# Constants in three groups, seven banks and another order for the products ahead of the first scan of a time mix

### What is the reference?

```python
xa = _ln(x, ln1_w, ln1_b)
sx = jnp.concatenate([state[:, 1:2] - xa[:, :1], xa[:, :-1] - xa[:, 1:]], axis=1)
xxx = jnp.tanh((xa + sx * maa_x) @ maa_w1).reshape(b, l, 5, DM)
xxx = jnp.einsum('blfd,fde->blfe', xxx, maa_w2)
xm = xa[:, :, None] + sx[:, :, None] * (maa_stack + xxx)
xk, xw, xv, xr, xg = (xm[:, :, j] for j in range(5))
w = jnp.exp(-jnp.exp(time_decay + jnp.tanh(xw @ td_w1) @ td_w2)).reshape(b, l, h, s_)
r = (xr @ Wr.T).reshape(b, l, h, s_)
k = (xk @ Wk.T).reshape(b, l, h, s_)
v = (xv @ Wv.T).reshape(b, l, h, s_)
g = jax.nn.silu(xg @ Wg.T)
...
def step(s, rkvw):
    r_t, k_t, v_t, w_t = rkvw
    a = k_t[..., :, None] * v_t[..., None, :]
    out = jnp.einsum('bhi,bhij->bhj', r_t, u * a + s)
    s = a + w_t[..., :, None] * s
    return (s, out)
```

### Which lines change?

The constants are loaded in three groups with a semaphore each: what the norm needs, what the five mixes and the decay need, and the rest. VectorE begins its moments without waiting for constants; ScalarE rounds the weights of the mixes behind the norm. The copies of `maa_w2` come in five loads in place of fifteen. The products ahead of the slots go through seven banks in turn (the two and the five of the scan), and their order is changed: the mixes of k, w and v come first; the low part of v and the first two spread pairs come ahead of g and r. Two of the four decay products stand behind the spread, and the first scan waits for one decay in place of four.

```diff
-        s_const, s_spread, s_power = sem("const_loaded"), sem("spread_rounded"), sem("power_set")
+        s_base, s_lora, s_const = sem("base_loaded"), sem("lora_weights_loaded"), sem("const_loaded")
+        s_spread, s_power = sem("spread_rounded"), sem("power_set")
...
-            return bank[number[what, b, i] % 2]
-
-        consts = ((ident[:, :], "ident"), (vec[:, :], "vec"), (before[:, :, :, :, :], "before"), (spread_raw, "spread"), (w_maa1[:, :, :], "maa1"), (w_td2[:, :], "td2"),
-                  (w_td1[:, :, :], "td1"), (gather[:, :, :], "gather"), (heads[:, :], "heads"), (heads_out[:, :], "heads_out"),
-                  (heads_in[:, :], "heads_in"), (heads_back[:, :], "heads_back"), (s0[:, :, :, :], "s0"))
-        consts += tuple((raw[f][32 * i:32 * i + 32, :], ("maa2", f)) for f in range(5) for i in range(3))
-        CONSTS = len(consts)
+            return banks[home[number[what, b, i]]]
+
+        base = ((ident[:, :], "ident"), (vec[:, :], "vec"), (before[:, :, :, :, :], "before"))
+        lora_weights = ((w_maa1[:, :, :], "maa1"), *((raw[f], ("maa2", f)) for f in range(5)), (spread_raw, "spread"), (w_td1[:, :, :], "td1"), (w_td2[:, :], "td2"))
+        consts = ((gather[:, :, :], "gather"), (heads[:, :], "heads"), (heads_out[:, :], "heads_out"), (heads_in[:, :], "heads_in"),
+                  (heads_back[:, :], "heads_back"), (s0[:, :, :, :], "s0"))
+        BASE, LORA, CONSTS = 16 * len(base), 16 * len(lora_weights), 16 * len(consts)
...
+            def free(at):
+
+                if at in holds:
+                    pe.wait_ge(s_took[taken[holds[at]][0]], taken[holds[at]][1])
+
+            def use(what, b, i, at=None):
 
                 n = len(taken)
+                at = n % 2 if at is None else at
                 who = TAKER.get(what, "act")
                 takes[who] += 1
                 number[what, b, i] = n
+                free(at)
+                holds[at] = n
+                home.append(at)
                 taken.append((who, takes[who]))
-                if n >= 2:
-                    pe.wait_ge(s_took[taken[n - 2][0]], taken[n - 2][1])
-                return bank[n % 2]
+                return banks[at]
+
+            def early():
+
+                return len(taken) % len(banks)
...
             def first_projections():
 
                 for ft in range(FT):
-                    turn("a", 0, ft)
+                    turn("a", 0, ft, early())
+                pe.wait_ge(s_lora, LORA)
                 for i in range(2):
-                    lora_in(0, i)
-                for f in range(2):
+                    lora_in(0, i, early())
+                for f in range(3):
                     for ft in range(FT):
-                        mix_in(0, f, ft)
-                quarter(0, 0, 0)
-                decay_in(0)
-                for ft in range(FT):
-                    mix_in(0, 2, ft)
-                for o in range(FT):
+                        mix_in(0, f, ft, early())
+                quarter(0, 0, 0, early())
+                for ft in range(FT):
+                    mix_in(0, 3, ft, early())
+                decay_in(0, early())
+                quarter(0, 2, 0, early())
+                decay_out(0, 0, early())
+                for ft in range(FT):
+                    mix_in(0, 4, ft, early())
+                decay_out(0, 1, early())
+                pe.wait_ge(s_spread, 1)
+                spread_pair(0, 0)
+                spread_pair(0, 2)
+                quarter(0, 3, 0)
+                for o in range(2, FT):
                     decay_out(0, o)
-                quarter(0, 2, 0)
-                for ft in range(FT):
-                    mix_in(0, 3, ft)
-                quarter(0, 3, 0)
-                for ft in range(FT):
-                    mix_in(0, 4, ft)
...
+                        elif start:
+                            free(2 + n + e)
...
-            pe.wait_ge(s_const, CONSTS * 16)
+            pe.wait_ge(s_base, BASE)
             first_projections()
-            pe.wait_ge(s_spread, 1)
+            pe.wait_ge(s_const, CONSTS)
             for b in range(B):
                 side = Beside(bonuses(b), quarters(b, 4), *([quarters(b, 3, 1), rest(b - 1)] if b else [quarters(0, f, 1) for f in (2, 0, 3)]),
                               *([front(b + 1), mixes(b + 1), quarters(b + 1, 0), decays(b + 1), quarters(b + 1, 2), quarters(b + 1, 3, 0, 1)] if b + 1 < B else []))
-                if b == 0:
-                    spread_pair(0, 0)
-                    spread_pair(0, 2)
...
+            for dst, name in base:
+                sp.dma_start(dst, dram[name]).then_inc(s_base, 16)
+            for dst, name in lora_weights:
+                sp.dma_start(dst, dram[name[0]][name[1]] if type(name) is tuple else dram[name]).then_inc(s_lora, 16)
             for dst, name in consts:
-                sp.dma_start(dst, dram[name[0]][name[1]] if type(name) is tuple else dram[name]).then_inc(s_const, 16)
+                sp.dma_start(dst, dram[name]).then_inc(s_const, 16)
...
-                Beside(front(0)).take(END)
-                for f in range(4):
+                norm = Beside(front(0))
+                norm.take(12)
+                act.wait_ge(s_lora, LORA)
+                for f in range(5):
+                    act.copy(w_stack[:, f, :], raw[f]).then_inc(s_whi, 1)
+                act.copy(spread[:, :, :], spread_raw).then_inc(s_spread, 1)
+                norm.take(END)
+                for f in range(5):
                     stack_of(0, f)
                 quarter(0, 0, 0)
                 decay_in(0)
-                for o in range(FT):
+                quarter(0, 2, 0)
+                high(0)
+                for o in range(2):
                     decay_out(0, o)
-                quarter(0, 2, 0)
-                stack_of(0, 4)
+                act.wait_ge(s_const, CONSTS)
+                for jj in range(4):
+                    first_state(0, jj)
                 quarter(0, 3, 0)
+                for o in range(2, FT):
+                    decay_out(0, o)
...
-            act.wait_ge(s_const, CONSTS * 16)
-            for f in range(5):
-                act.copy(w_stack[:, f, :], raw[f]).then_inc(s_whi, 1)
-            act.copy(spread[:, :, :], spread_raw).then_inc(s_spread, 1)
+            act.wait_ge(s_base, BASE)
             first_projections()
-            for jj in range(4):
-                first_state(0, jj)
             for b in range(B):
...
+                    if f == 4:
+                        low(0)
                     for ft in range(FT):
                         add(0, f, ft)
...
+                dve.wait_ge(s_base, BASE)
                 for f in range(2):
                     low_stack(0, f)
                 for f in range(5):
                     for ft in range(FT):
                         multiply(0, f, ft)
-                    if f < 3:
-                        low_stack(0, f + 2)
+                        if f < 3 and ft == 1:
+                            low_stack(0, f + 2)
...
-            dve.wait_ge(s_const, CONSTS * 16)
             first_projections()
+            dve.wait_ge(s_const, CONSTS)
             for b in range(B):
                 side = Beside(bonuses(b), *([rest(b - 1)] if b else []), *([front(b + 1), stacks(b + 1), mixes(b + 1)] if b + 1 < B else []))
                 if b == 0:
-                    dve.wait_ge(s_dec, FT)
+                    dve.wait_ge(s_dec, 1)
                     outer(0, 0)
                 for i in range(SLOTS):
                     n, ft, j = SLOTS * b + i, i // N, i % N
+                    if b == 0 and i + 1 == N:
+                        dve.wait_ge(s_dec, FT)
...
-    data["m_maa2"] = a[l + "maa_w2"]
+    data["m_maa2"] = np.concatenate([a[l + "maa_w2"]] * 3, axis=1)
```

More of the change, by code:

```diff
@@ L1724, in time_mix @@
         number, taken, takes = {}, [], {"act": 0, "dve": 0}
+        banks = bank + wide
+        home, holds = [], {}
         def summed(what, b, i):
@@ L1746, in _ @@
         def _(pe):
-            def use(what, b, i):
+            def free(at):
+                if at in holds:
+                    pe.wait_ge(s_took[taken[holds[at]][0]], taken[holds[at]][1])
+            def use(what, b, i, at=None):
                 n = len(taken)
+                at = n % 2 if at is None else at
                 who = TAKER.get(what, "act")
@@ L1764, in weight, with turn @@
                 return w_big[n % 2]
-            def turn(k, b, ft):
+            def turn(k, b, ft, at=None):
                 pe.wait_ge(s_xn, QT * (LN[k, b] + 1))
-                dst, xn = use("turn_" + k, b, ft), turned(k, b)[0]
+                dst, xn = use("turn_" + k, b, ft, at), turned(k, b)[0]
                 for qt in range(QT):
@@ L1772, in turn, with feature_major @@
                 last.then_inc(s_summed, 1)
-            def feature_major(name, b, o, x):
+            def feature_major(name, b, o, x, at=None):
                 w = weight(name, b)
-                dst = use(name, b, o)
```

(50 more changed lines are left out.)

### What does the profiler show before the change?

How to read it: one execution, slowest core, us unless ns; L and a number is a source line. 1 busy time by engine, 2 the same in 40 slices (tenths; PEclk the granted TensorE clock), 3 DMA queues, 4 the chain that set the end, 5 groups by cost and what they waited for, 6 DMA issues and landing times. The chain is left out here.

```text
span 4924.0 us, 74850 instructions
## 1 busy us (share of the span) xinstructions
PE 4349.5 (88%) x27888; PEld 2744.5 (56%) x27888; DVE 2997.0 (61%) x4451; ACT 2394.3 (49%) x3721; POOL 2017.1 (41%) x1795
## 2 busy tenths in 40 slices
PE   8998799978998799978998799999999588898987
PEld 7886444436886444436887577777777332333332
DVE  2113577744555577744553688888888458677772
ACT  2112377762323377762223688888888232333222
POOL 2112577764443577764443210101000257566662
PEclk9999799998999799998999899999999788898988
DMA  5443433312232433312222311111110310011101
GB/s 211 163 152 112 128 91 100 103 46 96 91 95 69 131 90 97 103 48 94 90 94 83 111 37 47 31 42 46 31 32 19 115 38 31 31 55 43 60 35 52
DMA packets 214607, 387.11 MB, mean 79 GB/s; under 512 B 34864, under 2 KB 78768, under 8 KB 207056
## 3 DMA queue, kind: packets, MB, share of 16 engines
q1 hardware_dynamic: 214224, 381.88, 24.4%
HBM read 278.99 MB, written 102.76 MB: 78 GB/s over the span
## 5 line engine op out<-in xcount | busy, mean ns | idle before, releaser
L740 DVE CUSTOM_DVE_ANT_0 at_unused<-at_score,at_mask 128x1024 f32<-128x1024 f32 x512 | 607.1, 1215 | 295.1 <-PE at_score L566 237.9
L721 ACT ACTIVATE at_probs_t<-at_flat,at_key_bias 128x512 f32<-128x512 f32 x1024 | 649.1, 685 | 264.6 <-PE at_flat L584 254.6
L652 POOL TENSOR_TENSOR at_pair<-at_probs_t 128x512 f32<-128x512 f32 x512 | 642.0, 1287 | 160.8 <-ACT at_probs_t L721 150.2
L1077 DVE CUSTOM_DVE_ANT_0 at_probs<-at_score,at_mask 128x1024 f32<-128x1024 f32 x512 | 617.6, 1220 | 107.0 <-PE at_score L917 81.0
L932 PE MATMUL at_half<-at_ident,at_probs 128*128 128x128 f32 x4096 | 567.7, 283 | 58.2 <-issue 43.9
L1036 ACT ACTIVATE at_probs<-at_probs,at_low 128x1024 f32<-128x1024 f32 x512 | 594.2, 1161 | 0.2 <-DVE at_low L1077 0.2
L932 PEld LDWEIGHTS at_half<-at_ident,at_probs 128*128 128x128 f32 x4096 | 451.7, 143 | 186.1 <-DVE at_probs_t L1067 95.2
L584 PE MATMUL at_flat<-at_q_st,at_k_st 128*128 128x512 f32 x1024 | 422.2, 454 | 31.9 <-ACT at_probs_t L721 18.2
L2273 POOL TENSOR_TENSOR mix_y<-mix_r_t,mix_state 128x512 f32<-128x512 f32 x256 | 328.5, 1287 | 251.6 <-DVE mix_state L2437 203.0
L1032 ACT COPY at_probs_t<-at_half 128x512 f32<-128x512 f32 x608 | 348.5, 590 | 163.4 <-PE at_half L932 155.9
L584 PEld LDWEIGHTS at_flat<-at_q_st,at_k_st 128*128 128x128 f32 x1024 | 173.1, 188 | 379.6 <-ACT at_probs_t L721 226.5
(11 more groups left out here) (277 smaller groups left out, 8435.3 us busy)
## 6 DMA issues: line engine op xcount, KB each, us to landing
at_k_st<-spill_k SPq DMA_DIRECT2D x384, 128.0 KB, 2.6
at_q_st<-spill_q SPq DMA_DIRECT2D x576, 64.0 KB, 2.2
ff_w_fc<-in_w_fc SPq DMA_DIRECT2D x128, 256.0 KB, 2.7
ff_w_pr<-in_w_pr SPq DMA_DIRECT2D x128, 256.0 KB, 3.0
mix_w_big<-in_m_big SPq DMA_DIRECT2D x31, 1024.0 KB, 4.8
spill_k<-kv_k_hi SPq DMA_DIRECT2D x72, 256.0 KB, 2.0
spill_k<-kv_k_lo SPq DMA_DIRECT2D x72, 256.0 KB, 2.3
spill_v<-kv_v_st SPq DMA_DIRECT2D x72, 256.0 KB, 2.0
```

The lines of the kernel that those rows point to most:

```text
L652: last = pool.tensor_tensor(pair[(4 * n + kp) % 3][:, j, :], probs_t[2 * kp % 4][:, j, :], probs_t[(2 * kp + 1) % 4][:, j, :], ALU.add)
L721: act.activation(probs_t[k % 4][:, j, :], flat[j % 2][:, :], ACT.Exp, bias=key_bias[:, col:col + 1], scale=-1.0).then_inc(s_exp, 1)
L740: dve.tensor_tensor_reduce(out=unused[t % 2][:, :], in0=buffer(n, t)[:, :], in1=mask[b % 2][:, :], scale=1.0, scalar=3.0e38, op0=ALU.add, ...
L1077: dve.tensor_tensor_reduce(out=probs[t % RING][:, :], in0=score[:, t % 2, :], in1=mask[b % 2][:, t // HPG, :], scale=1.0, scalar=3.0e38, o ...
```

### How fast was the old version?

| what | before |
|---|---|
| time, median of 3 runs | 4930.15 us (4918.72 to 4935.63) |
| the profiled execution, its time | 4925.82 us |
| its span in the profile | 4924.0 us |
| mean granted clock of TensorE | 0.937 of full speed |
| the time mix begins (x is asked for) | 3889.74 us |
| TensorE busy over the span | 4349.5 us (88%) |
| VectorE, ScalarE, GpSimd | 61%, 49%, 41% |

### What was predicted before the run?

The prediction took the lead before the first scan as what the change moves, the loop's work being unchanged: 32 us at the scan, 26 at TensorE's loop start, so 4930.15 less 26 gives 4904 us, between 4887 and 4918.

### Faster or slower?

New time over old: 0.9927, so faster.

The new kernel takes 4893.26 us, median of 4 runs (4885.23 to 4899.24), beside 4928.11 us for the old one (4 runs). The ratio is 0.9927 with a 95% interval from 0.9913 to 0.9941. That is 35 us less by the medians and 36 by the ratio (29 to 43 by its interval), where 26 were forecast. The profiled execution took 4891.4 us, its span is 4889.4 us, and the mean granted clock is 0.941.

A forecast was written before the change was run, and what follows sets the result against it.

The forecast's parts named there:

- the step that failed: TensorE's loop start: 32 us at the scan, less 6.5 us of products behind the spread, leaves 26 us won.
- Constants: Start of the lead: moments need x alone, begin about 3894.9 instead of 3904.90, 10 us won; lora casts stay hidden.
- Adds of the mixes end to end: GpSimd in the lead: with seven banks, adds of k, w, v and r run nearly end to end, about 3928 to 3948.
- Low half of v ahead of g: End of the lead: low half of v goes before g's adds, so spread near 3954 and first scan near 3957.
- The rival: Loop's first slots: leftover quarters of v, k and r wait for one another, give the lead back; 4928 us, same 0.14.

The follow-up runs named there:

- The kernel before with TensorE kept busy: The kernel before with five more products on TensorE in its 4.40 us wait for the low part of v; one run of 4928.44 us.

### Why was the prediction right in direction and short in size?

The main cause of the gain is that the first scan of the time mix comes 33.95 us earlier (64.80 us after x is asked for, against 98.75), and that the loop behind it follows that scan. The span from that request to the end fell by 35.61 us. In all six traces the r product of the early slots starts 15.5 to 16.1 us behind the first scan, and with the parts undone one by one, which put the scan 9.29, 11.29 and 21.88 us later than in the new kernel, the end came 11.22, 12.68 and 21.51 us later.

The measured 4893.26 us lie within the stated 4887 to 4918, 6 us from the lower end. That range was taken from the 17 us between the old kernel's own times and not from a doubt about any step, so that it took in the step that failed is in part luck.

- **Constants.** The forecast was that VectorE, freed of the wait for all constants, would begin 10 us earlier. It began 10.30 us earlier. With one group of loads put back, and with it the casts of the lora weights ahead of the norm, the first scan came 9.29 us later and the kernel took 4902.40 us. Right, but for the casts, which should have stayed hidden: they cost about 1 us (last section).
- **Adds of the mixes end to end.** The forecast was that seven banks would let GpSimd add k, w, v and r without gaps, from about 3928 to 3948 us. The trace has 3930.54 to 3950.13, in an execution whose time mix began 1.01 us later. The times are right, but the banks do it only with the new order, which carries more than they do: with two banks and the new order the scan came 11.29 us later (4905.64 us), with seven banks and the old order 21.88 us later (4917.08 us). Undone one by one the three parts cost 9.29, 11.29 and 21.88 us, together 42.5, more than the 33.95 that all three bring, so some of them need another for part of their worth. That these are banks and order is argued and not shown by a run of its own: with the new constants and seven banks but the old order the scan came only 12.07 us earlier than in the kernel before, and the constants alone had won 10.30 of that at the moments. The Trainium skill, "Perfetto Trace Analysis", section "Matmuls", advises letting independent groups of matmuls rotate through different PSUM banks; the run with two banks in place of seven, the new order kept, agrees with its 11.29 us.
- **Low half of v ahead of g.** The forecast was a spread near 3954 and a scan near 3957 us; measured 3953.44 and 3955.55. Right, and slightly better than said. No run moved the low half alone; with the whole old order back the spread waited 6.22 us for it.
- **The step that failed** is the deduction from 32 us at the scan to 26 us. It took TensorE's own start of the loop as what counts, at 3987 us before and near 3961 after, delayed by the product of r and two decay products behind the spread. They do stand there, and the first product beside the slots came at 3960.33. But in the old kernel that product came at 3990.97 and not at 3987, behind a further wait of 2.20 us for a scan, so that even by this mark 31.65 us were won. And TensorE then waits for a later scan in either kernel (2.58 us before, 1.67 after), so those products fill time that it would have waited, and cost nothing: the third product beside the slots was won 33.96 us, as much as the scan. The kernel before with TensorE kept busy showed the same from the other side: a v product faster by 1.39 us bought only a longer wait for the scan (4.00 us). With the scan as the mark the forecast would have been 32 us, within 4 us of the measured gain.
- **A term that was missing.** The r product of the early slots took 5.39 us at a clock granted in part before, 3.70 after. That is 1.69 of the 1.71 us by which the first load in the loop is nearer to the first scan. The time of this product varied from trace to trace (3.70 to 6.08 us over six), so it is no firm part of the gain. The wait ahead of it does not decide it alone: behind 1.67 us it took 3.70 in the new kernel, behind 1.64 us 5.40 with one group of constants put back.
- **The rival**, early slots that wait for one another and give the lead back, did not come: 33.95 us at the first scan became 35.66 at the first load in the loop and 35.61 at the end.

### What carries over to other kernels?

When a pipeline has a busiest engine and yet that engine meets a wait in its first iterations, measure a shift of the start by the event that it waits for (here the first scan), not by its own first instruction. Here the work moved behind that event was free, since it filled a wait. In a lead where each engine works off its products in a fixed order, try more buffers and a better order together: without the banks 11.29 of the 33.95 us were lost again here, without the order 21.88.

### What did the runs show of the hardware?

The casts of the lora weights, moved into the wait for the difference, moved VectorE's five subtractions of 32x512 beside GpSimd's adds: 5.90 us for five against 3.09 alone, and the four adds took 5.49 us against 4.58. In the three traces with the casts ahead of the norm the four adds took 4.57 to 4.58 us, in the three with the casts in that wait 5.48 to 5.49. These 0.91 us on GpSimd lie on the path to the lora product: 10.59 us are won where the adds begin and 9.58 at the product that waits for them. The Trainium skill, "SBUF — State Buffer", section "Who interferes with whom", says that a VectorE instruction with two SBUF inputs contends with a GpSimd instruction that reads SBUF; the trace agrees, with single subtractions from 673 to 1752 ns in place of 674 to 681.

TensorE's clock stood at 0.50 from 3984 to 3991 us in the kernel before, behind a wait of 4.40 us and while it waited another 2.20. With five more products put into the first wait it stood at 1.00 from 3984 to 3987, and the v product behind them took 3.70 us in place of 5.09.
